# Cross-attention layers: the softmax normalisation of each head on GpSimd instead of VectorE, and a new cut of the weight pieces' low parts

## Chip, cores and metric

The program runs on the 8 cores of one Trainium2 chip. Each core computes 2 of the 16 batch entries; the cores share nothing but the weights in memory. The metric is the device time in microseconds of the slowest core, median of several runs. Each core has five engines with a queue of instructions of its own: TensorE (PE, with its weight loads shown as PEld), VectorE (DVE), ScalarE (ACT), GpSimd (POOL) and SyncE (SP), which here only starts transfers.

## What is computed

One self-attention block over 256 channels x 128 positions (8 pairs of heads, 16 units of work on a core), then two cross-attention layers with 16 heads of width 128 over a context of 128 rows, and an MLP. The cross layers, cut from the reference:

```python
qh = (q_in @ wq + bq).reshape(b, q_len, H, K)
kh = jnp.concatenate([kh, bias_k], axis=1)      # 129 keys
vh = jnp.concatenate([vh, bias_v], axis=1)
logits = jnp.einsum('bqhk,bthk->bhqt', qh, kh) / scale
weights = jax.nn.softmax(logits, axis=-1)
ctx = jnp.einsum('bhqt,bthk->bqhk', weights, vh).reshape(b, q_len, H * K)
return ctx @ wo + bo
```

## The kernel before

**Weight pieces.** All weights arrive as pieces of 128 x 1024 float32 in one of four `raw` buffers, loaded by SP in a fixed order. A load waits until both parts of the low half of the piece four places back are written (L353 to L359). Each piece is split into a high part (rounded to fp32r by ACT, L481, all 1024 columns) and a low part, raw minus high. Of the low part DVE makes the columns 0 to 447 (L694) and POOL the other 576 (L417). Both wait for ACT's high part, and neither for the other. Every projection is then three matmuls (L146 to L148): high x low, low x high, high x high.

**A step of a cross layer.** Each layer has `STEPS` = 20 steps, h = 0 to 19, written out by hand for each engine as a software pipeline over the heads. In step h, PE does in this order: transposes of head h-3 (L1039), scores of head h-1 (L1129), the query projection of head h (6 matmuls), in some steps a key or value projection, the output product of head h-5 (6 matmuls) and the weighted values of head h-3 (L1048). The piece `("qo", ly, j)` serves the heads 2j and 2j+1, and is split in step 2j-1. Pieces of other kinds (keys and values of the next layer, MLP) are split in further steps, listed in `SPLIT_CROSS`: 13 steps of the first layer and 12 of the second have a piece.

**DVE in a step:** copy of the transposed probabilities of head h-3 out of PSUM (L875), row maximum of head h-1 (L878), low part of the weighted values of head h-4 (L769), then `head_norm` of head h-2: wait for its exponentials, reciprocal of the row sums (L777), and one multiplication for each of the two batch entries, 128 x 128 each (L781). Then the low part of the step's piece, if there is one (L694), and the evacuation of a value projection, if there is one (L719). In the steps 16 to 19 `head_norm` comes first.

**ACT in a step:** high part of the weighted values of head h-4 (L626), exponentials of head h-1 with their row sums (L632), query of head h (L515), high part of the piece of step h+1 (L481). **POOL** has only the low parts of the pieces in the steps, and around the layers an addition of a bias (L425) and a small copy (L432). The normalised probabilities lie in three rotating buffers `cp`; PE's transposes of head h-3 wait for `norm_done` and for the low part of the weighted values of head h-5. In the self-attention stage, POOL already normalises half of the probabilities in one multiplication with a broadcast factor (L445, 128 x 512).

In the trace, `cp` and `cpT` are carved out of `v0_sb` and so are named `v_sb`, `hT` lies in `pTB`/`pTA`, and `hT_hi`, `hT_lo` in `q0h`.

Of the kernel before, what the change touches and what calls it, by code (L numbers as in the profile page):

```python
# [23 lines left out]
ALU = mybir.AluOpType  # L24
# [3 lines left out]
P = 128  # L28
CORES = 8
B = 2  # L30
# [4 lines left out]
H = 16  # L35
# [25 lines left out]
def in_steps(split, steps):  # L61

    return [piece for step in range(steps) for piece in split.get(step, [])]


STEPS = H + 4
# [4 lines left out]
HELD = ("wo0", "qo")  # L71
SHORT = [x for x in PIECES if x[0] not in HELD]
LONG = [x for x in PIECES if x[0] in HELD]
RAW_SLOTS, SHORT_SLOTS, LONG_SLOTS = 4, 5, 4
WARM_UPS, WARM_NORM, WARM_TRANSPOSED = 9, 9, 5
HI_ACT = 1024
LO_DVE = 448


def columns(piece, count=PIECE):  # L80

    return count // 2 if piece in HALVES else count
# [27 lines left out]
def cross_jobs(ly, h):  # L110

    found = [("Q", ly, h)] if h < H else []
    return found + ([CROSS_FILL[ly][h]] if h in CROSS_FILL[ly] else [])
# [43 lines left out]
def build(nc, d, out):  # L157
    with ExitStack() as ctx:
# [47 lines left out]
        cp = [from_spare(B, P + 1) for _ in range(3)]  # L206
        c_nmax, c_sums, c_rsum = (sb(f"c_{n}", [P, 3, B]) for n in ("nmax", "sums", "rsum"))
# [54 lines left out]
        def param(ly, which, first=0, count=H):  # L262
            at = SMALL["params"][0] + H * (4 * ly + which) + first
            return small[:, at:at + count]
# [69 lines left out]
        def unit(ly, h):  # L334

            return H * ly + h if 0 <= h < H else None
# [64 lines left out]
        @block.gpsimd  # L401
        def _(pool):
            pool.memset(eps[:], EPS).then_inc(const, 1)
            pool.memset(mean_w[:], 1.0 / P).then_inc(const, 1)
            pool.memset(ones[:], 1.0).then_inc(const, 1)

            def split(piece):

                if LO_DVE == PIECE:
                    return  # L410
                hi, lo = hi_lo(piece)
                cut = slice(columns(piece, LO_DVE), columns(piece))
                if HI_ACT > LO_DVE:
                    pool.wait_ge(split_hi_act, NUMBER[piece] + 1)
                if HI_ACT < PIECE:
                    pool.wait_ge(split_hi_dve, NUMBER[piece] + 1)
                pool.tensor_tensor(lo[:, cut], raw_of(piece)[:, cut], hi[:, cut].bitcast(F32), ALU.subtract).then_inc(split_lo_pool, 1)  # L417

            def add_bias(n):

                pool.wait_ge(out_bias_in, 16 * B * (n + 1))
                pool.wait_ge(xn_ready, B * (n + 1))

                pool.wait_ge(hT_lo_ready, KT * (n + 1))
                pool.tensor_tensor(flat(X[:]), flat(X[:]), flat(out_bias[:]), ALU.add).then_inc(bias_added, 1)  # L425

            def bias_k(ly):

                if ly:
                    pool.wait_ge(s_done, H * ly)  # L430
                for b in range(B):
                    pool.tensor_copy(k_sb[:, :, b, P:P + 1], param(ly, BIAS_K).rearrange("p (h o) -> p h o", o=1)).then_inc(bias_k_ready, 1)  # L432

            for piece in SPLIT_AHEAD:
                split(piece)
            for s in range(UNITS):
                p, b = divmod(s, 2)
                for piece in SPLIT_SELF.get(s, []):
                    split(piece)

                pool.wait_ge(rec0_done, 2 * s + 2)

                pool.wait_ge(normA_done, s + 1)
                factor = rsum[1][:, b, :].rearrange("p (i o) -> p i o", o=1).to_broadcast([P, 2, L])
                pool.tensor_tensor(probs[1][b][:], probs[1][b][:], factor, ALU.mult).then_inc(normB_done, 1)  # L445
                if s == SHIFT_STEP - 2:
                    pool.wait_ge(shift_rows_in, 32)
                    pool.tensor_tensor(shift_diff, shift_rows, shift_off, ALU.subtract).then_inc(shift_ready, 1)
                if s == 4:
                    bias_k(0)  # L450
            for piece in SPLIT_BRIDGE:
                split(piece)
            add_bias(0)
            for ly in range(LAYERS):
                for h in range(STEPS):
                    for piece in SPLIT_CROSS[ly].get(h, []):
                        split(piece)
                if ly == 0:
                    bias_k(1)
                    for piece in SPLIT_BETWEEN:  # L460
                        split(piece)
                add_bias(ly + 1)
# [218 lines left out]
        def _(dve):  # L681
            def split(piece):

                i, (hi, lo) = NUMBER[piece], hi_lo(piece)
                if HI_ACT < PIECE:
                    dve.wait_ge(raw_in[i % RAW_SLOTS], 16 * (i // RAW_SLOTS + 1))
                    wait_slot(dve, piece)
                    cut = slice(columns(piece, HI_ACT), columns(piece))
                    dve.tensor_copy(hi[:, cut], raw_of(piece)[:, cut]).then_inc(split_hi_dve, 1)
                    if HI_ACT < LO_DVE:  # L690
                        dve.wait_ge(split_hi_dve, i + 1)
                dve.wait_ge(split_hi_act, i + 1)
                cut = slice(0, columns(piece, LO_DVE))
                dve.tensor_tensor(lo[:, cut], raw_of(piece)[:, cut], hi[:, cut].bitcast(F32), ALU.subtract).then_inc(split_lo_dve, 1)  # L694

            def evac(job):
# [72 lines left out]
                    dve.scalar_tensor_tensor(half_of(av_lo, u), weighted(u), param(ly, BIAS_V, h - 4, 1), half_of(av_hi, u).bitcast(F32),  # L769
                                             ALU.add, ALU.subtract).then_inc(av_lo_ready, 1)  # L770

            def head_norm(ly, h):

                if (u := unit(ly, h - 2)) is not None:
                    i = u % 3
                    dve.wait_ge(exp_done, u + 1)
                    dve.reciprocal(c_rsum[:, i, :], c_sums[:, i, :]).then_inc(rec_done, 1)  # L777
                    dve.wait_ge(rec_done, u + 1)
                    for b in range(B):
                        row = cp[i][:, b, 0:P]  # L780
                        ins = dve.tensor_scalar(row, row, c_rsum[:, i, b:b + 1], None, ALU.mult)  # L781
                    ins.then_inc(norm_done, 1)


            dve.wait_ge(zu_hi, 1)
# [11 lines left out]
            for s in range(UNITS):  # L797
                p, b = divmod(s, 2)
# [17 lines left out]
                for it in range(2):  # L816
                    row = probs[0][b][:, it, :]
                    ins = dve.tensor_scalar(row, row, rsum[0][:, b, it:it + 1], None, ALU.mult)  # L818
# [28 lines left out]
            for i in range(B * KT):  # L847
                ins = dve.tensor_scalar(diag[:, P * i:P * i + P], ident, rstd0[:, i:i + 1], None, ALU.mult)
# [16 lines left out]

            for ly in range(LAYERS):
                for h in range(STEPS):
                    if h >= H:

                        head_norm(ly, h)  # L870
                    if (u := unit(ly, h - 3)) is not None:
                        dve.wait_ge(t_done, u + 1)

                        wait(dve, av_done, u - 1)
                        dve.tensor_copy(flat(cpT[u % 2]), turned(u)).then_inc(pT_ready, 1)  # L875
                    if (u := unit(ly, h - 1)) is not None:
                        dve.wait_ge(s_done, u + 1)
                        dve.tensor_reduce(c_nmax[:, u % 3, :], SB[u % 2][:].rearrange("p (b t) -> p b t", b=B)[:, :, 0:P + 1], AX_X,  # L878
                                          ALU.max, negate=True).then_inc(max_done, 1)
                    weighted_low(ly, h)  # L880
                    if h < H:
                        head_norm(ly, h)
                    for piece in SPLIT_CROSS[ly].get(h, []):
                        split(piece)
                    for job in cross_jobs(ly, h):
                        if job[0] == "V":
                            evac(job)

                dve.wait_ge(o_done, H * (ly + 1))
                dve.wait_ge(bias_added, ly + 1)  # L890
                for b in range(B):
                    dve.tensor_tensor(X[:, b, :], X[:, b, :], OUT[:, 256 * b:256 * b + 256], ALU.add).then_inc(x_added, 1)
                norm_stats(ly + 1)
                evac_next = iter(job for job in (BETWEEN if ly == 0 else []) if job[0] == "V")
                norm_rows(ly + 1)
                if ly == 0:
                    evac(next(evac_next))
                scale_offset(ly + 1)
                if ly == 0:
                    split(SPLIT_BETWEEN[0])  # L900
                normed_low(ly + 1)
                if ly == 0:
                    evac(next(evac_next))
                    split(SPLIT_BETWEEN[1])
# [363 lines left out]
```

## Time and profile before

| | |
|---|---|
| Median of 3 runs | 258.86 us (258.67 to 259.67) |
| The profiled execution | 259.95 us; its slowest core (core 2) spans 258.2 us, the others 256.1 to 257.3 us |
| PE, DVE, ACT, POOL busy | 96%, 73%, 73%, 38% of the span |
| Steps of the first cross layer | about 127 to 179 us |
| Steps of the second | about 190 to 239 us |
| MLP | from about 245 us |

The profile shows one execution of the slowest core. The time of the execution is 1.75 us longer than the span. A line of the timeline gives the start, the duration, the engine, the line of the program, the operation, what it writes and reads, and in brackets how long the engine had sat idle and what ended that. Durations of instructions in a row overlap a little, so that the distance of two starts says what an instruction costs its engine.

### The profile page before, as it was taken

The page shows a single profiled execution, that of the slowest core. Times are in us where ns is not written, and L with a number is a line of the kernel's source. Part 1 is how long each engine was busy: PE and PEld are TensorE (multiplying, and loading weights), DVE is VectorE, ACT ScalarE, POOL GpSimd, SP SyncE. Part 2 cuts the span into 40 slices and gives each one's busy share as a digit, 9 for nine tenths or more (in the row PEclk, how much of TensorE's full clock was granted, in tenths as well). Part 3 has the DMA queues.
Part 4 walks back from the last instruction along what each step waited for, and adds up shares of the span by engine and source line. Part 5 has one row for each costly group of instructions (what it writes and reads, how often), then busy time and mean ns, then how long its engine had stood idle before and what let it go on. Part 6 is the DMA issues. An engine that isn't in the chain of part 4 may idle for free.

```text
span 258.2 us, 5740 instructions; the slowest of 8 cores (256.1 to 258.2 us)
## 1 busy us (share of the span) xinstructions
PE 246.9 (96%) x1966; PEld 220.3 (85%) x1966; DVE 187.7 (73%) x449; ACT 188.8 (73%) x493; POOL 97.0 (38%) x82
## 2 busy tenths in 40 slices
PE   6769999999999999999999999999999999999895
PEld 6658977887788878789989999999999999998895
DVE  1456886869577987558766887995957899986631
ACT  5359986879576896665887778976678899965490
POOL 1374564243142635423572222534266255510010
PEclk9979999999999999999999999999999999999999
DMA  6977244732201224162583533345354356700001
GB/s 161 272 204 225 102 140 119 109 89 81 84 17 68 81 86 161 18 230 81 124 260 107 165 110 136 102 167 146 119 165 135 112 178 183 91 3 0 3 1 41
DMA packets 10076, 30.18 MB, mean 117 GB/s; under 512 B 1120, under 2 KB 2880, under 8 KB 10048
## 3 DMA queue, kind: packets, MB, share of 16 engines
q1 hardware_dynamic: 9616, 28.25, 37.4%
q10 hardware_dynamic: 432, 1.57, 2.4%
q8 instruction: 16, 0.26, 0.4%
q14 instruction: 12, 0.10, 0.1%
HBM read 29.54 MB, written 0.28 MB: 115 GB/s over the span
## 4 chain that ended last, share of the span: by engine, by line
PE 69%; DVE 11%; ACT 8%; issue 6%; DMA 3%; SPq 1%; POOL 1%; ACTq 0%
PE bank L146 15%; PE bank L148 12%; PE bank L147 12%; PE bank L1003 6%; PE bank L973 6%; PE bank L988 5%; PE bank L1129 3%; DMA raw<-in_w 3%; PE bank L1048 2%; PE bank L1039 2%; ACT v_sb L632 2%; ACT av_hi L626 2%; DVE av_lo L769 2%; DVE v_sb L781 1%; ACT long_hi L481 1%
## 5 line engine op out<-in xcount | busy, mean ns | idle before, releaser
L417 POOL TENSOR_TENSOR short_lo<-raw,short_hi 128x576 fp32r<-128x576 f32 (+1 forms) x34 | 48.4, 1425 | 59.5 <-ACT short_hi L481 57.3
L417 POOL TENSOR_TENSOR long_lo<-raw,long_hi 128x576 fp32r<-128x576 f32 x17 | 25.6, 1508 | 36.3 <-ACT long_hi L481 36.0
L481 ACT ACTIVATE short_hi<-raw 128x1024 fp32r<-128x1024 f32 (+1 forms) x34 | 34.4, 1011 | 3.9 <-DMA raw<-in_w_halves 2.6
L632 ACT ACTIVATE v_sb<-bank,c_nmax 128x129 f32<-128x129 f32 x64 | 23.0, 366 | 13.5 <-DVE c_nmax L878 13.2
L694 DVE TENSOR_TENSOR short_lo<-raw,short_hi 128x448 fp32r<-128x448 f32 (+1 forms) x34 | 27.8, 817 | 5.0 <-ACT short_hi L481 5.0
L445 POOL TENSOR_TENSOR pB<-pB,rsumB 128x512 f32<-128x512 f32 x16 | 17.0, 1061 | 34.7 <-DVE pA L818 34.7
L805 DVE TENSOR_REDUCE nmaxA<-bank 128x2 f32<-128x512 f32 x16 | 11.0, 688 | 15.3 <-PE bank L973 15.2
L781 DVE TENSOR_SCALAR v_sb<-v_sb,c_rsum 128x128 f32<-128x128 f32 x64 | 21.2, 372 | 1.1
L573 ACT ACTIVATE pA<-bank,nmaxA 128x256 f32<-128x256 f32 x32 | 14.9, 470 | 9.4 <-DVE nmaxA L805 9.2
L146 PE MATMUL bank<-q0h,long_hi 128*128 128x256 f32 x64 | 20.5, 321 | 0.6 <-DVE v_sb L719 0.4
L1129 PE MATMUL bank<-k_sb,v_sb 128*128 128x129 f32 x128 | 19.8, 277 | 0.1
L1048 PE MATMUL bank<-v_sb 128*128 128x128 f32 x128 | 19.5, 274 | 0.0
L146 PE MATMUL bank<-c_lo,short_hi 128*128 128x256 f32 x64 | 19.3, 302 | 0.1
L508 ACT ACTIVATE k_sb<-bank,small 128x256 f32<-128x256 f32 x32 | 13.4, 475 | 7.7 <-PE bank L148 7.6
L146 PE MATMUL bank<-short_lo,c_hi 128*128 128x256 f32 x64 | 18.4, 288 | 0.3 <-ACT k_sb L508 0.3
L146 PE MATMUL bank<-long_lo,av_hi 128*128 128x256 f32 x64 | 18.4, 288 | 0.2 <-DVE av_lo L769 0.2
L626 ACT ACTIVATE av_hi<-bank,small 128x256 fp32r<-128x256 f32 x32 | 15.3, 478 | 4.3 <-PE bank L1048 4.3
L769 DVE SCALAR_TENSOR_TENSOR av_lo<-bank,small,av_hi 128x256 fp32r<-128x256 f32 x32 | 15.3, 479 | 4.0 <-ACT av_hi L626 3.6
L481 ACT ACTIVATE long_hi<-raw 128x1024 fp32r<-128x1024 f32 x17 | 18.0, 1062 | 0.0
L147 PE MATMUL bank<-c_hi,short_lo 128*128 128x256 f32 x64 | 18.0, 281 | 0.0
L147 PE MATMUL bank<-q0h,long_lo 128*128 128x256 f32 x64 | 18.0, 281 | 0.0
L148 PE MATMUL bank<-q0h,long_hi 128*128 128x256 f32 x64 | 18.0, 281 | 0.0
(162 smaller groups left out, 866.2 us busy)
## 6 DMA issues: line engine op xcount, KB each, us to landing
raw<-in_w SPq DMA_DIRECT2D x47, 512.0 KB, 3.5
raw<-in_w_halves SPq DMA_DIRECT2D x4, 256.0 KB, 5.0
v_sb<-shift_dram ACTq DMA_DIRECT2D x2, 512.0 KB, 4.7
u_raw<-in_out_biases SPq DMA_DIRECT2D x6, 128.0 KB, 7.7
shift<-shift_dram SPq DMA_DIRECT2D x1, 512.0 KB, 7.1
shift<-shift_dram ACTq DMA_DIRECT2D x1, 512.0 KB, 5.5
X<-in_x SPq DMA_DIRECT2D x1, 256.0 KB, 3.9
u_raw<-in_u SPq DMA_DIRECT2D x1, 256.0 KB, 4.1
```

The source lines that it names most:

```text
L146: pe.matmul(out, w_hi, m_lo, start=start, stop=False, skip_group_check=skip)
L147: pe.matmul(out, w_lo, m_hi, start=False, stop=False, skip_group_check=skip)
L148: return pe.matmul(out, w_hi, m_hi, start=False, stop=stop, skip_group_check=skip)
L417: pool.tensor_tensor(lo[:, cut], raw_of(piece)[:, cut], hi[:, cut].bitcast(F32), ALU.subtract).then_inc(split_lo_pool, 1)
L481: act.activation(hi[:, cut], raw_of(piece)[:, cut], ACT.Copy).then_inc(split_hi_act, 1)
L626: act.activation(half_of(av_hi, u), weighted(u), ACT.Identity, bias=param(ly, BIAS_V, h - 4, 1)).then_inc(av_hi_ready, 1)
L632: ins = act.activation(cp[u % 3][:, b, :], SB[u % 2][:, 256 * b:256 * b + P + 1], ACT.Exp, bias=c_nmax[:, u % 3, b:b + 1], accum_out=c_sum ...
L694: dve.tensor_tensor(lo[:, cut], raw_of(piece)[:, cut], hi[:, cut].bitcast(F32), ALU.subtract).then_inc(split_lo_dve, 1)
L769: dve.scalar_tensor_tensor(half_of(av_lo, u), weighted(u), param(ly, BIAS_V, h - 4, 1), half_of(av_hi, u).bitcast(F32), ALU.add, ALU.subtr ...
L781: ins = dve.tensor_scalar(row, row, c_rsum[:, i, b:b + 1], None, ALU.mult)
L1048: ins = pe.matmul(weighted(u)[:, P * b:P * b + P], v_sb[:, b, P * (h - 3):P * (h - 3) + P], cpT[u % 2][:, b, :], start=True, stop=True)
L1129: ins = pe.matmul(SB[u % 2][:, 256 * b:256 * b + P + 1], q_sb[u % 2][:, b, :], k_sb[:, h - 1, b, :], start=True, stop=True)
```

## The change

In the cross layers, VectorE keeps only the reciprocal of a head's row sums (`head_sums`), one step earlier than before and at the end of the step (behind the piece's low part). GpSimd multiplies the probabilities of both batch entries with the broadcast reciprocal in one instruction of 128 x 256, behind its part of the step's piece. Of the 25 pieces that are split in the steps of the cross layers, VectorE takes 640 low columns instead of 448 and GpSimd 384 instead of 576; all other pieces are cut as before.

```diff
+CROSS_PIECES = in_steps(SPLIT_CROSS[0], STEPS) + in_steps(SPLIT_CROSS[1], STEPS)
 LO_DVE = 448
+LO_DVE_CROSS = 640
+
+def lo_dve(piece):
+
+    return LO_DVE_CROSS if piece in CROSS_PIECES else LO_DVE
...
-                cut = slice(columns(piece, LO_DVE), columns(piece))
+                cut = slice(columns(piece, lo_dve(piece)), columns(piece))
...
+            def head_norm(ly, h):
+
+                if (u := unit(ly, h - 1)) is not None:
+                    i = u % 3
+                    pool.wait_ge(rec_done, u + 1)
+                    factor = c_rsum[:, i, :].rearrange("p (b o) -> p b o", o=1).to_broadcast([P, B, P])
+                    pool.tensor_tensor(cp[i][:, :, 0:P], cp[i][:, :, 0:P], factor, ALU.mult).then_inc(norm_done, 1)
...
                     for piece in SPLIT_CROSS[ly].get(h, []):
                         split(piece)
+                    head_norm(ly, h)
...
-                cut = slice(0, columns(piece, LO_DVE))
+                cut = slice(0, columns(piece, lo_dve(piece)))
...
-            def head_norm(ly, h):
-
-                if (u := unit(ly, h - 2)) is not None:
+            def head_sums(ly, h):
+
+                if (u := unit(ly, h - 1)) is not None:
                     i = u % 3
                     dve.wait_ge(exp_done, u + 1)
                     dve.reciprocal(c_rsum[:, i, :], c_sums[:, i, :]).then_inc(rec_done, 1)
-                    dve.wait_ge(rec_done, u + 1)
-                    for b in range(B):
-                        row = cp[i][:, b, 0:P]
-                        ins = dve.tensor_scalar(row, row, c_rsum[:, i, b:b + 1], None, ALU.mult)
-                    ins.then_inc(norm_done, 1)
...
-                    if h >= H:
-
-                        head_norm(ly, h)
...
                     weighted_low(ly, h)
-                    if h < H:
-                        head_norm(ly, h)
                     for piece in SPLIT_CROSS[ly].get(h, []):
                         split(piece)
+                    head_sums(ly, h)
```

## Rows read from the trace of the kernel before

**Rows 1.** The page's busy times and its slices of PE and clock.

```profile
PE 246.9 (96%) x1966; PEld 220.3 (85%) x1966; DVE 187.7 (73%) x449; ACT 188.8 (73%) x493; POOL 97.0 (38%) x82
PEclk9979999999999999999999999999999999999999
```

**Rows 2.** Waits of PEld, 125 to 245 us: waited for, us in total, times, longest.

```profile
PEld bank L1039 <- DVE v_sb L781: 2.9, 11, 0.3
```

**Rows 3.** Timeline of PEld: the first and the last in a pair, and the unnamed one.

```profile
141.86 0.20 PEld L1039 LDWEIGHTS bank<-small,v_sb 128*128 128x128 f32 x2 [0.16 <-DVE v_sb L781]
...
172.11 0.20 PEld L1039 LDWEIGHTS bank<-small,v_sb 128*128 128x128 f32 x2 [0.16 <-issue]
...
224.62 0.20 PEld L1039 LDWEIGHTS bank<-small,v_sb 128*128 128x128 f32 x2 [0.27 <-DVE v_sb L781]
```

**Rows 4.** Timeline of PE, the transposes that open a step: a pair of steps.

```profile
155.17 0.38 PE L1039 MATMUL bank<-small,v_sb 128*128 128x128 f32 x2
...
157.96 0.44 PE L1039 MATMUL bank<-small,v_sb 128*128 128x128 f32 x2
...
158.60 0.36 PE L146 MATMUL bank<-q0h,long_hi 128*128 128x256 f32 x1
...
160.53 0.38 PE L1039 MATMUL bank<-small,v_sb 128*128 128x128 f32 x2
```

**Rows 5.** The same in the second layer, where no piece is left.

```profile
229.73 0.38 PE L1039 MATMUL bank<-small,v_sb 128*128 128x128 f32 x2
...
232.25 0.38 PE L1039 MATMUL bank<-small,v_sb 128*128 128x128 f32 x2
```

**Rows 6.** Timeline of DVE in one step with a piece.

```profile
155.59 0.42 DVE L875 COPY v_sb<-bank 128x256 f32<-128x256 f32 x1 [0.65 <-PE bank L1039]
...
156.52 0.48 DVE L769 SCALAR_TENSOR_TENSOR av_lo<-bank,small,av_hi 128x256 fp32r<-128x256 f32 x1
156.92 0.15 DVE L777 RECIPROCAL c_rsum<-c_sums 128x2 f32<-128x2 f32 x1
157.11 0.80 DVE L781 TENSOR_SCALAR v_sb<-v_sb,c_rsum 128x128 f32<-128x128 f32 x2
157.82 0.61 DVE L694 TENSOR_TENSOR long_lo<-raw,long_hi 128x448 fp32r<-128x448 f32 x1
...
159.81 0.48 DVE L781 TENSOR_SCALAR v_sb<-v_sb,c_rsum 128x128 f32<-128x128 f32 x2
```

**Rows 7.** Timeline of POOL: pieces at 120, 128 and 156 us.

```profile
120.26 1.43 POOL L417 TENSOR_TENSOR short_lo<-raw,short_hi 128x576 fp32r<-128x576 f32 x1 [3.37 <-ACT short_hi L481]
...
128.61 1.85 POOL L417 TENSOR_TENSOR long_lo<-raw,long_hi 128x576 fp32r<-128x576 f32 x1 [1.76 <-ACT long_hi L481]
...
156.19 1.43 POOL L417 TENSOR_TENSOR long_lo<-raw,long_hi 128x576 fp32r<-128x576 f32 x1 [3.92 <-ACT long_hi L481]
```

**Rows 8.** Timeline of DVE: its parts of the pieces at 120 and 128 us.

```profile
120.72 1.45 DVE L694 TENSOR_TENSOR short_lo<-raw,short_hi 128x448 fp32r<-128x448 f32 x1
...
128.56 0.63 DVE L694 TENSOR_TENSOR long_lo<-raw,long_hi 128x448 fp32r<-128x448 f32 x1 [0.55 <-ACT long_hi L481]
```

**Rows 9.** Timeline of ACT, the same step as rows 6.

```profile
155.06 1.06 ACT L481 ACTIVATE long_hi<-raw 128x1024 fp32r<-128x1024 f32 x1
...
157.11 0.20 ACT L632 ACTIVATION_READ_ACCUMULATOR v_sb<-bank,c_nmax 128x1 f32 x1
```

**Rows 10.** POOL's lines L445 and L417: durations in ns, least/median/longest, first and last start.

```profile
L445 POOL TENSOR_TENSOR pB<-pB,rsumB x16: 1041/1042/1355, 24.3 to 101.6; 128x512 f32<-128x512 f32 x16
...
L417 POOL TENSOR_TENSOR short_lo<-raw,short_hi x34: 793/1427/1870, 5.9 to 222.9; 128x576 fp32r<-128x576 f32 x30, 128x288 fp32r<-128x288 f32 x4
```

**Rows 11.** Groups of DVE by form: count, busy us, mean ns, idle before.

```profile
L756 DVE TENSOR_TENSOR q0h<-pTB,q0h 128x256 fp32r<-128x256 f32 x3 | 1.3, 426 | 0.1
```

**Rows 12.** Timeline of ACT where each step has a piece: exponentials of a step.

```profile
212.47 0.37 ACT L632 ACTIVATE v_sb<-bank,c_nmax 128x129 f32<-128x129 f32 x1
```

**Rows 13.** Timeline of DVE: head 15 of the second layer.

```profile
234.62 0.48 DVE L781 TENSOR_SCALAR v_sb<-v_sb,c_rsum 128x128 f32<-128x128 f32 x2
```

## The prediction, made before the changed kernel was run

> **What bounds the kernel now.** I read the page first. PE is busy for 96% of the span and its clock is full in the cross layers, while the other engines have a quarter of the span or more to spare [rows 1]. So a change can gain only where PE stands still, and it loses wherever it makes PE stand still. Next come the waits of PE's weight loads over both cross layers. One entry dominates: the transposes of line 1039 wait 11 times, 2.9 us in all and 0.3 us at most, for VectorE's normalisation at line 781 [rows 2]; once more, for 0.16 us, they wait for something not named [rows 3]. The change touches just this wait.
>
> The timeline of PE gives its price. Where no piece is left, a step lasts 232.25 - 229.73 = 2.52 us [rows 5]. In a pair of steps with a stall they last 2.79 and 2.57 us, 160.53 - 155.17 = 5.36 us together [rows 4]. The pair is 0.32 us longer than 2 x 2.52 = 5.04: the stall itself, and some 0.05 us by which the pipeline of weight loads and matmuls starts behind it.
>
> The timelines of VectorE and GpSimd show where the stall comes from. In the step with a piece the two multiplications take 0.80 us, in the step without one 0.48 [rows 6]. GpSimd works at its 576 columns from 156.19 to 157.62 [rows 7], and VectorE's multiplications, begun at 157.11, end at 157.91; PE's transposes start at 157.96. The two engines exclude each other in such work. At 120 us GpSimd is first by 0.46 us, and VectorE's 448 columns take 1.45 us instead of 0.61; at 128 us VectorE is first by 0.05, keeps its 0.63, and GpSimd needs 1.85 instead of 1.43 [rows 7, 8]. The reciprocal and the low part of the weighted values, which reads PSUM, run beside GpSimd's part at 156 us in 0.15 and 0.48 us [rows 6, 7] and aren't held up.
>
> **What goes.** 64 multiplications leave VectorE, 0.48 to 0.80 us for two. The probabilities of head h-1 are now normalised at the end of step h or early in h+1, and PE asks for them at the start of step h+2. Where there was no slack there are about 2 us, so the wait of [rows 2] should vanish. Of its 11 occurrences, nine (five from 147 to 169 us, four from 208 us to the last of them at 224.62) are full ones of 0.27 to 0.30 us in pairs like that of [rows 4]: 9 x 0.32 = 2.9 us. The first, at 141.86, is half as long, 0.16 us [rows 3], and returns 0.2. The unnamed one, at 172.11 [rows 3], follows a step in which VectorE was held up in its multiplications by GpSimd; it returns 0.2. The last, in the second layer's tail, is treated below. Sum of what goes: 3.3 us.
>
> **What comes, on GpSimd.** Its part of a piece shrinks from 576 to 384 columns. Least and median durations of the two sizes, 0.793 for 288 and 1.427 for 576 [rows 10], give 2.2 ns a column: about 1.00 us. The new multiplication is shown by no row. Line 445 does the same operation in place with a broadcast factor on 512 columns in 1.04 us [rows 10]; that is an upper bound. With the intercept of line 417, 0.16 us, the half takes 0.16 + 0.44 = 0.60 us. Half of 1.04, 0.52, is the lower bound. I take 0.60, since line 445 is the nearest row. In all, GpSimd loses 25 x 0.43 and gains 32 x 0.60 us, 8.5 us more work, on an engine that is busy for 38% [rows 1].
>
> The Trainium skill, "GPSIMD Engine Reference", section "Engine selection", speaks against this move: elementwise work with two inputs belongs on VectorE, GpSimd being about twice as slow. The rows give 0.60 against 0.48 us here. By a factor of two it would be 0.96 us, an estimate from that page, and the time some 259.8 us by the working of rival 2.
>
> **What comes, on VectorE.** 256 columns of such a subtraction take 0.43 us [rows 11] and 448 take 0.61 [rows 6], 0.95 ns a column, so 640 take 0.80 us. Bounds: 0.61, were nothing added, and 0.80 + 1.00 = 1.80 if it always waited for a whole GpSimd part.
>
> **Do the pieces come in time?** All times now are from the start of VectorE's copy in a step (155.59) [rows 6]. ACT's high part is ready at +0.53 [rows 9]; GpSimd starts at +0.60 [rows 7] and will end at +1.60. VectorE is ready for its part at +1.33, where the reciprocal stood (156.92), and is held until about +1.47 (in the pair at 120 us it ended 0.48 us behind GpSimd's end, 0.13 less than its own 0.61). It ends at +2.27. PE asks for the piece in the next step at 158.60 - 157.96 = 0.64 us behind its transposes, thus at 2.52 - 0.42 + 0.64 = +2.74. There are 0.4 to 0.5 us of slack. Today the same part is ready at +2.84, because of the multiplications in front of it; raw buffers are therefore freed sooner and SP's loads come no later.
>
> **The added waits.** VectorE now waits in each step for the exponentials of the same step. They end at +1.72 (157.31) [rows 9]. In a step with a piece VectorE gets there at +2.27 and waits for nothing. Without a piece it stands from +1.33 to +1.72; queued behind are the reciprocal (0.15 to 0.19), in a few steps a value evacuation, and the next copy at +2.52. None is late. GpSimd waits for the reciprocal; queued behind are the multiplication and its part of the next piece. With a piece in each step this closes a loop: GpSimd's part 1.00, VectorE's part behind it 0.80 - 0.13, reciprocal 0.15, handover 0.07, multiplication 0.60, in all 2.49 us, against a step of 2.52. It just fits. Were VectorE held until GpSimd's recorded end, without the 0.13, the loop would last 2.62 us, 0.10 more than a step, and some 12 steps would lose 1.2 us (rival 1).
>
> The Trainium skill, "SBUF — State Buffer", section "SBUF: two separate sides", calls the shared port pair an exclusive lock that is held for the whole instruction, the loser blocking fully. Its "fully" speaks for the loop of 2.62 us and a time of 257.1 us, the pair at 120 us for 2.49 us and the forecast below.
>
> ACT is close to full there too: the exponentials at 212.47 begin with nothing idle before them [rows 12]. I subtract 0.2 us for small frictions in these 13 steps or so.
>
> **The tail.** Head 15 has no slack: its multiplications begin at 234.62, take 0.48 us [rows 13], and PE waits for them, the eleventh time. On GpSimd it is 0.60 and a handover of some 0.05, so the tail gets 0.1 to 0.2 us longer; I take 0.1. The tail of the first layer has projections beside it.
>
> **The sum.** 3.3 - 0.2 - 0.1 = 3.0 us. Against the profiled execution of 259.95 us that makes 256.95. This execution was 1.1 us above the median of the runs; from the median of 258.86 us the forecast is **255.9 us**. A measurement of this kernel can tell about 0.5%, 1.3 us, from no change.
>
> **Rivals.**
>
> 1. *The wait changes its owner.* The wait on line 781 goes, but in the pairs PE's query projection waits for VectorE's 640 columns, or the scores wait for a delayed maximum. For it: the loop leaves 0.03 us, and ACT and VectorE have almost no idle time there. Against it: 0.4 us of slack in steps with one piece. If 1.2 us of the gain is eaten (the loop of 2.62 us), the time is 257.1, if half of it, 258.86 - 1.5 = 257.4 us. I take 257.3 us.
>
> 2. *GpSimd becomes the bound (slower).* With a multiplication of x us, the loop lasts 1.89 + x. From x = 0.63 on, each step of a run of pieces (about 12 in the two layers) grows by x - 0.63. The 3.1 us gained are eaten at x = 0.63 + 3.1/12 = 0.89. At the upper bound 1.04 the loss is 4.9 us against 3.1 gained: 260.7 us. For it: the operation on this shape stands in no row, and 0.79 us for 288 columns of two full operands is near. Against it: line 445's rate.
>
> 3. *Nothing measurable.* The stall isn't what sets the end, as something else (loads, ACT) paces the layers, and 0.3 us come back: 258.5 us. Against it: PE has next to no other idle time there, and steps without a stall are indeed shorter.
>
> 4. *More than forecast.* VectorE, freed of 16 us of work, also takes 0.5 us out of the waits between the layers: 255.0 us.
>
> **Chances.** Forecast 0.64, rival 1 0.18, rival 2 0.07, rival 3 0.06, rival 4 0.05. Faster by over 0.5% (below 257.6) are the forecast, rival 4 and somewhat more than half of rival 1: 0.80. Within 0.5%: the rest of rival 1, and rival 3, 0.13. Slower: 0.07. The range reaches from rival 4 to past the middle of rival 1, with the scatter of the runs: 254.8 to 257.9.
>
> **What would show it.** In the changed profile the transposes of line 1039 have no wait on a normalisation before the tail; the pairs at 147 to 169 and 208 to 225 us last 5.04 to 5.1 us; GpSimd's new multiplication takes 0.55 to 0.65 us; VectorE's part of a piece takes 0.80 us, or 0.9 to 1.0 with the time it is held. Wrong would be: a new wait of lines 146 to 148 on VectorE's or GpSimd's low part, pairs longer than 5.2 us, or a multiplication above 0.85 us.

## Result, and the profile after

The changed kernel takes 255.86 us (median of 4 runs, 255.08 to 256.48), the kernel before, measured beside it, 259.01 us. The ratio is 0.9874, with a 95% interval of 0.9855 to 0.9893. The forecast was 255.9 us. A second measurement gave 255.94 us and 0.9870 (0.9848 to 0.9891). The profiled execution took 255.84 us, with a span of 254.0 us on its slowest core, core 7. From here on, the lines L146 to L148 of the kernel before are L153 to L155, the transposes L1046, the scores L1136, VectorE's part of a piece L710, its reciprocal L793, GpSimd's part L424 and its new multiplication L447.

First the page of the changed kernel: busy times and slices of the clock, for [rows 1].

```profile
PE 244.1 (96%) x1966; PEld 220.6 (87%) x1966; DVE 175.7 (69%) x385; ACT 189.5 (75%) x493; POOL 107.7 (42%) x114
...
PEclk9689999999999999999999999999999999999999
```

VectorE lost 12.0 us of work (rival 4 had reckoned with 16). GpSimd gained 10.7 (forecast: 8.5). By the sum of the durations, its multiplications take 19.6 us (forecast: 19.2), and its parts of the pieces shrank by 8.6 us instead of 10.8, as some of them are held by VectorE's longer parts; at 127.69 us one of 384 columns takes 1.64 us instead of 1.02. PE has the same 1966 matmuls. The waits of PE's weight loads over the cross layers, which answer to [rows 2]:

```profile
PEld bank L1027 <- DVE pTA L762: 0.9, 1, 0.9
PEld bank L1136 <- ACT v_sb L531: 0.8, 3, 0.3
...
PEld bank L1046 <- POOL v_sb L447: 0.3, 1, 0.3
```

Of the eleven waits for a normalisation, 2.9 us, one is left, in the second layer's tail. The wait of the scores for ACT's query was 0.3 us, once; now it is 0.8 in three pieces. PE's timeline over the pair of steps of [rows 4]:

```profile
153.43 0.38 PE L1046 MATMUL bank<-small,v_sb 128*128 128x128 f32 x2
...
155.95 0.38 PE L1046 MATMUL bank<-small,v_sb 128*128 128x128 f32 x2
...
156.53 0.36 PE L153 MATMUL bank<-q0h,long_hi 128*128 128x256 f32 x1
...
158.47 0.38 PE L1046 MATMUL bank<-small,v_sb 128*128 128x128 f32 x2
```

The pair lasts 158.47 - 153.43 = 5.04 us, two steps of 2.52, as without a piece. VectorE in that step, which answers to [rows 6]:

```profile
153.85 0.43 DVE L883 COPY v_sb<-bank 128x256 f32<-128x256 f32 x1 [0.60 <-PE bank L1046]
154.29 0.43 DVE L886 TENSOR_REDUCE c_nmax<-bank 128x2 f32<-128x258 f32 x1
154.76 0.48 DVE L785 SCALAR_TENSOR_TENSOR av_lo<-bank,small,av_hi 128x256 fp32r<-128x256 f32 x1
155.16 0.97 DVE L710 TENSOR_TENSOR long_lo<-raw,long_hi 128x640 fp32r<-128x640 f32 x1
156.06 0.15 DVE L793 RECIPROCAL c_rsum<-c_sums 128x2 f32<-128x2 f32 x1
```

and GpSimd, which answers to [rows 7]:

```profile
154.44 1.01 POOL L424 TENSOR_TENSOR long_lo<-raw,long_hi 128x384 fp32r<-128x384 f32 x1 [0.50 <-ACT long_hi L497]
156.29 0.61 POOL L447 TENSOR_TENSOR v_sb<-v_sb,c_rsum 128x256 f32<-128x256 f32 x1 [0.84 <-DVE c_rsum L793]
```

The collision is still there: GpSimd's part runs until 155.45, and VectorE's, begun at 155.16, takes 0.97 us instead of 0.81. But only a low part of a weight piece is held now, and it has slack. It ends at 156.13, 2.28 us behind the copy at 153.85, and PE asks for it at 156.53. The probabilities of the head are normalised at 156.90, and PE's transposes of that head begin at 158.47.

The cross layers in eight stretches, cut at PE's transposes and scores, in us (before core 2, after core 7):

| stretch | before | after | difference |
|---|---|---|---|
| first scores to step 5 of the first layer | 126.79 to 139.21 = 12.42 | 125.87 to 138.07 = 12.20 | -0.22 |
| steps 5 to 15 and the start of 16 | to 168.67 = 29.46 | to 166.03 = 27.96 | -1.50 |
| step 16 | to 172.14 = 3.47 | to 169.24 = 3.21 | -0.26 |
| its end, the work between, the second layer's start | to 196.69 = 24.55 | to 193.56 = 24.32 | -0.23 |
| steps 3 and 4 of the second layer | to 203.27 = 6.58 | to 200.35 = 6.79 | +0.21 |
| its steps with a piece each, and 14 | to 227.21 = 23.94 | to 223.03 = 22.68 | -1.26 |
| its last steps, to head 15 | to 235.16 = 7.95 | to 231.15 = 8.12 | +0.17 |
| to the transposes behind the layer | to 242.11 = 6.95 | to 237.96 = 6.81 | -0.14 |
| sum | 115.32 | 112.09 | **-3.23** |

The whole difference of the medians, 3.15 us, lies in this section. The two profiled executions differ by 4.11 us, of which 0.92 was already there at the first scores: an earlier start of the layers that says nothing on the change (over all kernels here the first scores start at 125.5 to 126.8 us). For every kernel below the same section was read. It scatters far less than the whole time: over the eight cores of the profiled executions it is 115.26 to 115.38 us before and 111.96 to 112.09 after.

Some of the smaller rows of the table belong together. The second layer's start comes 0.23 us earlier, and its steps 3 and 4 give 0.21 back; the tail's step is 0.17 longer, and the stretch behind it 0.14 shorter. Both pairs are nothing on balance. The first row is a gain of its own. The trace of the kernel before has two waits of the query projection for something not named, which the prediction passed over:

```profile
130.52 0.19 PEld L146 LDWEIGHTS bank<-q0h,long_hi 128*128 128x128 f32 x1 [0.36 <-issue]
...
194.46 0.19 PEld L146 LDWEIGHTS bank<-q0h,long_hi 128*128 128x128 f32 x1 [0.21 <-issue]
```

Each ends 0.06 to 0.07 us behind GpSimd's part of the layer's first `qo` piece to be split in the steps, which VectorE's part holds up: 1.85 us from 128.61 [rows 7], and this one:

```profile
192.53 1.86 POOL L417 TENSOR_TENSOR long_lo<-raw,long_hi 128x576 fp32r<-128x576 f32 x1 [2.05 <-ACT long_hi L481]
```

With 384 columns that part takes 1.64 us, and both waits are gone. In the first layer this returns 0.22 us. In the second, PE comes earlier to its transposes and then waits for ScalarE's query instead. After the change:

```profile
191.09 0.84 ACT L524 ACTIVATE k_sb<-bank,small 128x256 f32<-128x256 f32 x2 [0.33 <-PE bank L155]
...
193.46 0.49 ACT L531 ACTIVATE v_sb<-bank,small 128x256 f32<-128x256 f32 x1
```

```profile
194.00 0.52 PEld L1136 LDWEIGHTS bank<-k_sb,v_sb 128*128 128x128 f32 x4 [0.30 <-ACT v_sb L531]
```

ScalarE works from 191.09 to the end of that query without a gap. From the start of this evacuation of a key projection to the transposes of step 5 it is 9.26 us before and after, and 9.25 to 9.26 us in all kernels below but the one with the order alone (9.92).

### The profile page after: what moved, and what is told of

It reads as the page before. It is cut to its first block, busy times and chain, and to the rows that moved or that the text cites. A ratio compares the mean times of both kernels' runs of the same rounds, so it can differ in the third digit from the quotient of the medians.

```text
span 254.0 us, 5708 instructions; the slowest of 8 cores (252.5 to 254.0 us)
## 1 busy us (share of the span) xinstructions
PE 244.1 (96%) x1966; PEld 220.6 (87%) x1966; DVE 175.7 (69%) x385; ACT 189.5 (75%) x493; POOL 107.7 (42%) x114
## 4 chain that ended last, share of the span: by engine, by line
PE 84%; DVE 6%; ACT 4%; DMA 3%; issue 2%; SPq 0%; POOL 0%; ACTq 0%
PE bank L153 18%; PE bank L155 15%; PE bank L154 15%; PE bank L1010 6%; PE bank L980 6%; PE bank L995 5%; PE bank L1055 5%; PE bank L1136 5%; PE bank L1046 3%; DMA u_raw<-in_u 3%; ACT v_sb L648 1%; PE bank L1182 1%; DVE short_lo L710 1%; PE bank L1188 1%; PE bank L1183 1%
## 5 line engine op out<-in xcount | busy, mean ns | idle before, releaser
L424 POOL TENSOR_TENSOR short_lo<-raw,short_hi 128x576 fp32r<-128x576 f32 (+2 forms) x34 | 45.0, 1325 | 49.2 <-ACT short_hi L497 46.8
L447 POOL TENSOR_TENSOR v_sb<-v_sb,c_rsum 128x256 f32<-128x256 f32 x32 | 19.6, 611 | 31.8 <-DVE c_rsum L793 31.8
L710 DVE TENSOR_TENSOR short_lo<-raw,short_hi 128x448 fp32r<-128x448 f32 (+2 forms) x34 | 30.0, 882 | 3.9 <-ACT short_hi L497 3.9
L424 POOL TENSOR_TENSOR long_lo<-raw,long_hi 128x384 fp32r<-128x384 f32 (+1 forms) x17 | 20.4, 1202 | 8.3 <-ACT long_hi L497 8.1
L153 PE MATMUL bank<-q0h,long_hi 128*128 128x256 f32 x64 | 20.6, 322 | 0.4 <-DVE v_sb L735 0.4
L883 DVE COPY v_sb<-bank 128x256 f32<-128x256 f32 x32 | 13.6, 425 | 10.0 <-PE bank L1046 8.9
L1136 PE MATMUL bank<-k_sb,v_sb 128*128 128x129 f32 x128 | 19.9, 277 | 0.2
L153 PE MATMUL bank<-c_lo,short_hi 128*128 128x256 f32 x64 | 19.3, 302 | 0.1
L153 PE MATMUL bank<-short_lo,c_hi 128*128 128x256 f32 x64 | 18.4, 288 | 0.3 <-ACT k_sb L524 0.3
L153 PE MATMUL bank<-long_lo,av_hi 128*128 128x256 f32 x64 | 18.4, 288 | 0.2 <-DVE av_lo L785 0.2
```

What stands on the lines that cost most here:

```text
L153: pe.matmul(out, w_hi, m_lo, start=start, stop=False, skip_group_check=skip)
L447: pool.tensor_tensor(cp[i][:, :, 0:P], cp[i][:, :, 0:P], factor, ALU.mult).then_inc(norm_done, 1)
L1136: ins = pe.matmul(SB[u % 2][:, 256 * b:256 * b + P + 1], q_sb[u % 2][:, b, :], k_sb[:, h - 1, b, :], start=True, stop=True)
```

## Experiments

The theory: the gain is the removal of one collision, GpSimd's part of a piece against VectorE's multiplications, from a path without slack. Rivals: the one step of slack is enough, whoever multiplies; or one half of the change does all. The length of the section in each kernel stands in the table at the end of this part.

**The move alone.**

```diff
-LO_DVE_CROSS = 640
+LO_DVE_CROSS = 448
```

> GpSimd normalises as in the changed kernel, but all pieces keep the old cut (448 columns on VectorE, 576 on GpSimd). Loop theory (GpSimd's part, then VectorE's part behind it, reciprocal, handover, multiplication): 1.43 + 0.48 + 0.15 + 0.07 + 0.61 = 2.74 us against a step of 2.52, so the runs of steps with a piece each (about 12) grow by 0.22: 255.9 + 2.6 = 258.5 us, and the steps of the second layer from 203 us on last about 2.74. Rival (the move alone brings the gain, the cut only trims an idle engine): 255.9 us, steps of 2.52.

Measured: 256.86 us, ratio 0.9913 (0.9886 to 0.9940), between the two expectations. GpSimd's timeline in the second layer:

```profile
209.41 0.61 POOL L447 TENSOR_TENSOR v_sb<-v_sb,c_rsum 128x256 f32<-128x256 f32 x1 [0.63 <-DVE c_rsum L793]
209.99 1.43 POOL L424 TENSOR_TENSOR short_lo<-raw,short_hi 128x576 fp32r<-128x576 f32 x1
212.04 0.61 POOL L447 TENSOR_TENSOR v_sb<-v_sb,c_rsum 128x256 f32<-128x256 f32 x1 [0.63 <-DVE c_rsum L793]
212.61 1.43 POOL L424 TENSOR_TENSOR long_lo<-raw,long_hi 128x576 fp32r<-128x576 f32 x1
```

The loop exists: from part to part it is 2.62 us, longer than a step. But it is 0.12 shorter than forecast, and PE's slack covers the first steps; only three of them, from 213.8 us on, last 2.7 us instead of 2.52. In the first layer, where pieces stand mostly in every second step, these steps lose nothing; but GpSimd's long part of the first piece is back, and with it the 0.36 us wait for it (the first stretch takes 12.42 us, as before). So the move does most of the work by itself.

**The cut alone**, on the kernel before.

```diff
 LO_DVE = 448
+LO_DVE_CROSS = 640                # as in the change, with CROSS_PIECES and lo_dve
```

> The kernel before with the new cut alone (640 and 384 columns), VectorE normalises as before. GpSimd's part ends at +1.62 from VectorE's copy, so the multiplications that begin at +1.52 are hardly held and end at about +2.0, before PE asks at +2.10: the wait on them goes. But VectorE's step with a piece is 0.45 + 0.34 + 0.40 + 0.19 + 0.40 + 0.81 = 2.59 us. Theory that both parts are needed: 0.1 to 0.2 us more than 2.52 in each of some 12 steps with a piece each, 257 to 258 us. Rival (the collision was all there was, and the shorter GpSimd part removes it): 255.9 us.

Measured: 256.56 us, ratio 0.9904 (0.9881 to 0.9926): 2.5 of the 3.1 us, between the two expectations. The waits for a normalisation are nearly gone:

```profile
PEld bank L1046 <- DVE v_sb L788: 0.3, 2, 0.2
```

Its VectorE and GpSimd in one step:

```profile
154.55 0.42 DVE L882 COPY v_sb<-bank 128x256 f32<-128x256 f32 x1 [0.72 <-PE bank L1046]
...
156.00 0.48 DVE L788 TENSOR_SCALAR v_sb<-v_sb,c_rsum 128x128 f32<-128x128 f32 x2
156.39 0.82 DVE L701 TENSOR_TENSOR long_lo<-raw,long_hi 128x640 fp32r<-128x640 f32 x1
```

```profile
155.08 1.02 POOL L424 TENSOR_TENSOR long_lo<-raw,long_hi 128x384 fp32r<-128x384 f32 x1 [4.07 <-ACT long_hi L488]
```

GpSimd ends at 156.10, VectorE's multiplications begin at 156.00 and take their undisturbed 0.48 us. The stall is gone without any move. The section is 0.5 us longer than in the changed kernel, about half of it in each layer. In the second, where each step has a piece, the starts of VectorE's copies are 2.51 to 2.62 us apart, and so are PE's transposes: there its load is a likely cause. In the first, VectorE has idle time (0.72 us before this copy), and steps with a piece still last 2.56 to 2.59 us: the multiplications end at 156.48 and PE loads the weights for the next transposes at 156.53, so they still have no slack. No run varied these two causes by themselves.

**The order alone:** VectorE multiplies, one step earlier, behind its part of the piece; old cut.

```diff
-LO_DVE_CROSS = 640
+LO_DVE_CROSS = 448
 # VectorE, head_sums of head h-1
                     dve.reciprocal(c_rsum[:, i, :], c_sums[:, i, :]).then_inc(rec_done, 1)
+                    dve.wait_ge(rec_done, u + 1)
+                    for b in range(B):
+                        row = cp[i][:, b, 0:P]
+                        ins = dve.tensor_scalar(row, row, c_rsum[:, i, b:b + 1], None, ALU.mult)
+                    ins.then_inc(norm_done, 1)
 # GpSimd
-                    head_norm(ly, h)
```

> The order of the changed kernel (normalisation of head h-1 at the end of step h) with VectorE doing it and the old cut. Theory that the engine matters: GpSimd's 576 columns hold VectorE's part until +1.90, it ends at +2.51, reciprocal and multiplications follow until +3.1, the next copy is 0.6 us late and a pair of steps lasts about 5.3 us: 258.5 us or more. Rival (the gain is one step of slack, whoever multiplies): 255.9 us, pairs of 5.04.

Measured: 259.56 us, ratio 1.0023 (1.0009 to 1.0037). The theory holds, the rival falls: with this cut, a step of slack is worth nothing, as VectorE is then late. (The same order with the new cut was not run.) Its timeline and the waits of PE:

```profile
156.23 1.18 DVE L709 TENSOR_TENSOR long_lo<-raw,long_hi 128x448 fp32r<-128x448 f32 x1
157.33 0.15 DVE L792 RECIPROCAL c_rsum<-c_sums 128x2 f32<-128x2 f32 x1
157.52 0.48 DVE L796 TENSOR_SCALAR v_sb<-v_sb,c_rsum 128x128 f32<-128x128 f32 x2
157.92 0.42 DVE L887 COPY v_sb<-bank 128x256 f32<-128x256 f32 x1
```

```profile
PEld bank L1140 <- ACT v_sb L530: 3.1, 10, 0.4
...
PEld bank L1050 <- DVE v_sb L796: 0.2, 1, 0.2
```

VectorE's part is held by GpSimd's 576 columns (1.18 instead of 0.61 us), the copy and the maximum behind it come late, then the exponentials, then ACT's query, and PE's scores wait ten times for that. The wait changed its owner, as in rival 1.

**The collision made larger**, in the kernel before: 704 columns on GpSimd, 320 on VectorE.

```diff
-LO_DVE_CROSS = 640      # of the kernel with the cut alone
+LO_DVE_CROSS = 320
```

> The kernel before with a longer GpSimd part in the cross layers: 704 columns on GpSimd, 320 on VectorE. VectorE has 0.12 us less to do per piece and GpSimd 0.28 more. If the collision is the cause, VectorE's multiplications are held 0.28 us longer in each of nine pairs, the stalls grow from 0.3 to about 0.55 us and the time is about 261.5 us. If VectorE's load is the cause, the time falls, or stays at 259.0 us.

Measured: 262.14 us, ratio 1.0119 (1.0100 to 1.0137). VectorE and GpSimd in one step, and the waits:

```profile
156.51 1.06 DVE L788 TENSOR_SCALAR v_sb<-v_sb,c_rsum 128x128 f32<-128x128 f32 x2
157.49 0.47 DVE L701 TENSOR_TENSOR long_lo<-raw,long_hi 128x320 fp32r<-128x320 f32 x1
```

```profile
155.59 1.69 POOL L424 TENSOR_TENSOR long_lo<-raw,long_hi 128x704 fp32r<-128x704 f32 x1 [3.92 <-ACT long_hi L488]
```

```profile
PEld bank L1046 <- DVE v_sb L788: 5.3, 11, 0.6
```

With 0.26 us more on GpSimd and less work on VectorE, the multiplications take 1.06 instead of 0.80 us, and the same eleven waits grow from 2.9 to 5.3 us. The cause is the overlap with GpSimd's instruction, not VectorE's load.

**GpSimd's price raised, twice.** Two instructions of 128 columns instead of one of 256:

```diff
-                    factor = c_rsum[:, i, :].rearrange("p (b o) -> p b o", o=1).to_broadcast([P, B, P])
-                    pool.tensor_tensor(cp[i][:, :, 0:P], cp[i][:, :, 0:P], factor, ALU.mult).then_inc(norm_done, 1)
+                    for b in range(B):
+                        factor = c_rsum[:, i, b:b + 1].to_broadcast([P, P])
+                        ins = pool.tensor_tensor(cp[i][:, b, 0:P], cp[i][:, b, 0:P], factor, ALU.mult)
+                    ins.then_inc(norm_done, 1)
```

> The changed kernel with GpSimd's multiplication made as two instructions of 128 columns. With 0.16 us of fixed cost each, x is about 0.76 us. In the changed kernel the loop closes with nothing to spare (GpSimd's part 206.40 to 207.42, VectorE's until 208.10, reciprocal until 208.17, multiplication 208.25 to 208.86, next part 208.92), so 0.1 to 0.15 us more should show as a step of 2.6 us, from which PE is covered at first by its 0.4 us of slack: 256.5 us. If the loop has hidden slack: 255.9 us.

Measured: 255.91 us, ratio 0.9873 (0.9857 to 0.9890), the same as the changed kernel. But the trace shows the drift that was expected. GpSimd first, then VectorE's part:

```profile
208.76 1.02 POOL L424 TENSOR_TENSOR short_lo<-raw,short_hi 128x384 fp32r<-128x384 f32 x1
210.62 0.76 POOL L448 TENSOR_TENSOR v_sb<-v_sb,c_rsum 128x128 f32<-128x128 f32 x2 [0.84 <-DVE c_rsum L795]
211.33 1.01 POOL L424 TENSOR_TENSOR long_lo<-raw,long_hi 128x384 fp32r<-128x384 f32 x1
```

```profile
209.40 1.06 DVE L712 TENSOR_TENSOR short_lo<-raw,short_hi 128x640 fp32r<-128x640 f32 x1
211.92 1.11 DVE L712 TENSOR_TENSOR long_lo<-raw,long_hi 128x640 fp32r<-128x640 f32 x1
214.44 1.15 DVE L712 TENSOR_TENSOR short_lo<-raw,short_hi 128x640 fp32r<-128x640 f32 x1
```

The loop is 2.57 us with x = 0.76. Against PE's 2.52 it falls back by 0.05 us a step, and VectorE's part is held that much longer each time; the run of steps with a piece each ends before the 0.4 us of slack are used. The loop is 1.81 + x, not 1.89 + x: it leaves 0.10 us at x = 0.61, not 0.03. My sum had missed that the reciprocal starts 0.08 us ahead of the recorded end of the part, and GpSimd's next part 0.05 us ahead of the end of the multiplication; against these, the other terms came out 0.05 us longer in all.

Then a second multiplication of the same size, whose result nothing reads:

```diff
+                    wait(pool, extra_done, u)
+                    pool.tensor_tensor(extra[:], cp[i][:, :, 0:P], factor, ALU.mult).then_inc(extra_done, 1)
```

> The changed kernel with a second multiplication of the same size in front of each, into a buffer that nothing reads: GpSimd's price per head is x = 1.2 us instead of 0.61. Loop theory: 1.89 + 1.2 = 3.1 us a step in the runs of pieces, about 0.57 more in each of 12 steps: 262.7 us, slower than the kernel before, as x lies above 0.89. Rival (GpSimd's work only adds up, 1.02 + 1.2 = 2.2 us a step, below 2.52): 255.9 us.

Measured: 258.11 us, ratio 0.9956 (0.9940 to 0.9972): 2.2 us more than the changed kernel, where 7 were expected, and still faster than before. GpSimd's timeline:

```profile
212.47 0.61 POOL L450 TENSOR_TENSOR v_sb<-v_sb,c_rsum 128x256 f32<-128x256 f32 x1
213.04 1.58 POOL L425 TENSOR_TENSOR long_lo<-raw,long_hi 128x384 fp32r<-128x384 f32 x1
214.59 0.60 POOL L449 TENSOR_TENSOR extra<-v_sb,c_rsum 128x256 f32<-128x256 f32 x1
215.15 0.60 POOL L450 TENSOR_TENSOR v_sb<-v_sb,c_rsum 128x256 f32<-128x256 f32 x1
215.72 1.58 POOL L425 TENSOR_TENSOR short_lo<-raw,short_hi 128x384 fp32r<-128x384 f32 x1
```

and VectorE's part of the piece that GpSimd begins at 213.04:

```profile
212.75 1.01 DVE L713 TENSOR_TENSOR long_lo<-raw,long_hi 128x640 fp32r<-128x640 f32 x1
```

The order has turned: GpSimd comes so late that VectorE's part goes first, and GpSimd's takes 1.58 instead of 1.02 us. The reciprocal and the handover no longer stand in GpSimd's way, and a round is 215.72 - 213.04 = 2.68 us, not 3.1. Four steps of PE last 2.82 to 3.09 us, together 1.55 more than 2.52 each, and head 15 in the tail adds 0.6 (PE waits 0.9 us for it instead of 0.34). Both theories missed; the price of a busy GpSimd is real, and about a third of what the sum for the loop gave.

**The new waits taken out.** VectorE normalises head 15, and the value evacuation of step 4 moves behind the maximum of step 5.

```diff
 # GpSimd, head_norm
-                if (u := unit(ly, h - 1)) is not None:
+                if (u := unit(ly, h - 1)) is not None and h < H:
 # VectorE, head_sums, behind the reciprocal
+                    if h == H:
+                        dve.wait_ge(norm_done, u)
+                        ...
 # VectorE, in a step
+                    if h == 5:
+                        evac(cross_jobs(ly, 4)[1])
                     weighted_low(ly, h)
...
-                        if job[0] == "V":
+                        if job[0] == "V" and h != 4:
                             evac(job)
```

> The changed kernel with its two new waits taken out: head 15 of each layer is normalised by VectorE again (PE waited 0.34 us for GpSimd there, 0.16 for VectorE before), and the value evacuation of step 4 moves behind the maximum of step 5 (it stands before that maximum, and PE's scores at 140.94 us then wait 0.21 us for the query). If both waits are on the path: 0.2 + 0.2 less than the changed kernel, 255.5 us. If other work takes their place: 255.9 us.

> The kernel without the two new waits once more, for its distance to the changed kernel: 255.5 us.

> The changed kernel once more, beside the next one on the same chip: 255.9 us.

Measured: 255.57 us (0.9856, 0.9839 to 0.9873) and 255.78 us (0.9872, 0.9854 to 0.9890), beside 255.86 and 255.94 for the changed kernel. The step that had lasted 2.76 us is 2.52 again, and the wait for head 15 falls to this:

```profile
PEld bank L1055 <- DVE v_sb L799: 0.2, 1, 0.2
```

By the time alone this kernel can't be told from the changed one; by the section it can: 111.87 to 111.91 us on all cores of both executions, against 111.96 to 112.10. But that is only some 0.1 us, where the two waits had cost 0.24 and 0.10. The first stays away, but on most cores the nine steps behind it, which in the changed kernel last 22.56 us, now last 22.68. The second returns nothing: from the transposes of head 14 to those behind the layer it is 8.03 us before, 8.06 in the changed kernel and 8.09 in this one. The step for head 15 is shorter, and the one behind it longer by as much.

**A cut of 768**, and **the old cut for three early pieces** of the second layer:

```diff
-LO_DVE_CROSS = 640
+LO_DVE_CROSS = 768
```

> The changed kernel with 768 of the 1024 columns on VectorE and 256 on GpSimd. GpSimd's part takes 0.72 us and no longer holds VectorE, whose part takes 0.93; VectorE has 2.35 us of work in a step of 2.52. If PE's own 2.52 us are the limit, the steps stay at 2.52 and the time at 255.9 us; the first steps of the second layer, where VectorE's part is itself late (one step lasts 3.56 us with 640 columns and 3.35 with 448), may cost 0.1 to 0.2 more: 256.0 us. If the loop of GpSimd and VectorE is the limit, the time falls below 255.5 us.

```diff
+CROSS_PIECES = [x for x in CROSS_PIECES if x not in in_steps(SPLIT_CROSS[1], 4)]
```

> As the one before, and the three pieces of the steps 1 to 3 of the second layer go back to the old cut (448 on VectorE). If VectorE's longer part is what made the step at 193.6 us 0.2 us longer than before, that step is 3.35 us again and the time 255.3 us; if ACT's queue is, it stays at 3.56 and the time at 255.5 us.

With 768: 256.14 us, ratio 0.9885 (0.9865 to 0.9906), and the section 111.84 us. In the runs of pieces the steps stay at 2.50 to 2.52 us, though GpSimd's part (0.74 us) no longer holds VectorE's: the loop is not their limit. The section is 0.14 us shorter than in the repeat of the changed kernel, all of it in its first stretch (12.08 us), where GpSimd's part of the first piece is shorter again (1.50 us). The step at 193 us lasts 3.56 us, as with 640, so it doesn't grow with the cut. With the old cut for the early pieces (on top of the kernel without the new waits): 255.84 us, ratio 0.9875 (0.9859 to 0.9892). The step falls to 3.39 us, but the wait at the query projection is back (0.19 us), the stretch before the step is 0.2 us longer, and the section is 111.9 us as well. The expectations of both kernels took the longer step for a loss. It is none: step 5 begins 9.25 us behind ScalarE's evacuation whatever the cut, and the cut only decides where PE waits in between. That ScalarE's queue sets this time is shown for the scores at 194.00 us, and inferred for the rest.

| kernel | us | section |
|---|---|---|
| before | 259.0 | 115.32 |
| changed, twice | 255.86, 255.94 | 112.09, 111.98 |
| move alone | 256.86 | 112.80 |
| cut alone | 256.56 | 112.58 |
| order alone | 259.56 | 115.99 |
| longer GpSimd part | 262.14 | 118.07 |
| multiplication in two halves | 255.91 | 112.10 |
| multiplication doubled | 258.11 | 114.18 |
| new waits taken out, twice | 255.57, 255.78 | 111.90, 111.90 |
| cut of 768 | 256.14 | 111.84 |
| old cut for three early pieces | 255.84 | 111.90 |

## Why the prediction held, point by point

- **The stall and its price.** Right. The stalled pairs, 5.33 to 5.37 us each, became pairs of 5.04. The run with a longer GpSimd part shows that the overlap is the cause: the same eleven waits grow with it. By the Trainium skill, "SBUF — State Buffer", section "SBUF: two separate sides", whoever starts first holds the shared port pair for the whole instruction. The trace agrees, but for 0.13 us: VectorE's held part ends 0.68 us behind GpSimd's recorded end (156.13 and 155.45) and takes 0.81 us alone. The prediction had read the same 0.13 from the pair at 120 us, and took the loop of 2.49 us by it, not that of 2.62.
- **GpSimd's prices.** The multiplication takes 0.611 us (0.60 forecast), the part of a piece 1.02 (1.00). For the move as such this is a factor of 1.27 over VectorE's 0.48 us. This pair is not one of like with like: VectorE's two multiplications have only one input tensor each, and a factor for each partition. For the same subtraction of two tensors, 256 columns take 0.74 us on GpSimd (in the run with the cut of 768) and 0.43 on VectorE [rows 11], a factor of 1.7, and a further column 2.2 against 0.95 ns, a factor of 2.3. The Trainium skill, "GPSIMD Engine Reference", section "Engine selection", gives about two for operations with two inputs, and on these rows the traces agree with it in the main.
- **VectorE's price.** 0.81 us alone and 0.97 held (0.80 and 0.94 forecast). Its part is ready at +2.28 (+2.27), PE asks at +2.68 (+2.74).
- **The sum.** 3.0 forecast, 3.15 measured, 3.23 in the section of the two profiled cores. The term for what goes was right: 3.3 forecast, 3.26 measured (2.78 in the nine pairs, 0.22 around the first wait, 0.26 in step 16). The small terms were wrong, and that they cancel is luck. The 0.2 us for frictions in the steps with a piece each cost nothing there: the nine steps from 200.35 to 223.03 us last 2.52 us each. In their place came a wait of 0.24 us in one step of the first layer: VectorE's value evacuation of step 4 stands in front of the maximum, the exponentials and the query come late, and the scores wait. That is rival 1's mechanism, in a single step; the kernel before had the same lateness, hidden behind the stall that the change removed (its query ends at 142.03 us, just ahead of the scores at 142.08). The tail cost 0.03 us on balance, not 0.1: its step grew by 0.17 and the stretch behind it shrank by 0.14. And 0.22 us came back at the first layer's start, from a wait on GpSimd's low part for which the prediction had no term; it had said that PE has next to no other idle time there. In all 3.26 - 0.24 - 0.03 + 0.22 + 0.02 = 3.23 us, the last 0.02 from the second layer's start.
- **Which half does it.** The prediction spoke only of the whole, though its own times had the answer: with the new cut GpSimd's part ends when the old multiplications have hardly begun. Each half alone brings 2.2 to 2.5 of 3.1 us; they are two ways to the same end, and don't add up.
- **Rival 2 was mis-sized.** Its term "from x = 0.63 on each step grows by x - 0.63" failed twice. The constant is 1.81, not 1.89, so the threshold is 0.71. And the loop doesn't stay closed: when GpSimd is late enough, VectorE goes first, and a round at x = 1.2 is 2.68 us, not 3.1. So the break-even at 0.89 was wrong too. With x = 0.76 the time is 255.91 us, and with x = 1.2, above the upper bound of 1.04, it is 258.11, still less than before: the 260.7 us of that rival and the 259.8 for a factor of two were too long.
- **Rivals 3 and 4.** The stalls did set the pace, since the pairs shrank by what the prediction gave for them. Of rival 4 nothing came: the 0.23 us by which the second layer starts earlier are spent in its steps 3 and 4, and what was gained beside the stalls came from GpSimd's shorter part, not from a freer VectorE.

## What to carry to other kernels

If an engine is slow only in some steps, compare the duration of the same instruction between steps, and look for what runs on the engine beside it; here 0.80 against 0.48 us named the cause. Such a collision can be removed from either side: a shorter instruction on the one engine, or the held one taken off the path without slack. Order alone did not do it here, where the held engine had no time left in a step with a piece. When one stall goes, look for the next wait that it had hidden, which takes a part of the gain. And follow a small gain or loss into the stretch behind it before counting it: two of them were given back there.

## What was unexpected on the hardware

GpSimd's multiplication of 256 columns with a broadcast factor costs 0.61 us, and in two halves 0.76: 0.15 us for the additional instruction. A single instruction of 512 columns costs 1.04 us [rows 10], so a further column costs 1.7 ns. Its subtraction of two full operands costs 2.2 ns a column (0.74 us for 256, 1.02 for 384, 1.43 for 576, 1.69 for 704), so at 256 columns the multiplication is 0.13 us cheaper. The broadcast operand is a likely reason; but the two also differ in the operation and in the type of the result, and no run told these apart.
